# Two fused transformer-like layers on eight cores: the weight-quantizing units spread anew, a new order of work at the joints, a third result buffer, and 28 of 64 expert weight pieces cast to bf16 from memory to memory during the feed-forward stage

## The chip, the cores and the metric

The kernel runs on all 8 cores of one Trainium2 chip, each core on one batch element of 2048 tokens with 1024 features, with no exchange between cores. A core has TensorE (PE; its weight loads are shown as PEld), VectorE (DVE), ScalarE (ACT), GpSimd (POOL) and SyncE (SP), and 16 DMA engines. The time is that of the slowest core in device microseconds. The profile is of one execution, on the slowest core of it. Transfers issued by SyncE run in the hardware queue q1, those issued by GpSimd in the software queue q0.

## The reference

Per batch element x [2048, 1024]:

```
xn = layernorm(x)
s  = causal attention(xn), 16 heads of 64, no output projection
g  = silu(down(silu(gate(xq)) * up(xq)))     xq, h and all weights blockwise fp4 (blocks of 16); width 2816
x1 = x + s * g
xn = layernorm(x1)
z  = xn / rms(xn)
a, c, d = sigmoid(A z + A_b), sigmoid(C z), sigmoid(D z);  b = B z
h_t = a_t * h_(t-1) + d_t * b_t              scan over the tokens
s  = (c * h) out_w + out_b + xn
t  = rms-normalized xn;  top 2 of 8 experts by t gate_w, softmax weights
g  = silu(sum over the two experts of w * (gelu(t W1 + b1) W2 + b2)),  hidden width 2048
out = x1 + s * g
```

The expert weights W1, W2 are 64 pieces [128, 4096] of f32 in memory: 8 for each of 8 experts, 4 of W1 (`w1p`) and 4 of W2 (`w2p`).

## The kernel before

One program text is run by all five engines (`narrative`): each engine issues its own instructions in the order of the text, and `after(engine, token)` puts a wait into that engine's queue, `done_by` makes the token. So the order of the lines sets the order on each engine, the DMA queues of SyncE and GpSimd among them.

**Attention** (0 to 566 us). 8 head pairs, each in 40 steps of one 512-token query block and one 128-token key block (`step`, L677): scores, exponent on ScalarE, product with the values. Between the steps two generators are drained by a cost account. `filler` places the q, k and v projections of the next head pair. `work` (L610) places the 66 weight units (`weights`, L405): each loads 128 rows of a feed-forward weight, quantizes them on VectorE (`quant`, L342, 6.1 us by its account) and writes them back transposed (L424) or to memory. After step n, L688 adds 66 * 6.1 us times the step's share of all weights `wt`, so the units are spread evenly over the steps. `tail` (L571 to L596) normalizes a finished block through PSUM banks 6 and 7.

**Joint.** After the last step `work(1e9)` issues what is left of the units. Then the first three rows of 128 tokens of x are loaded (`load_xr`, L708), normalized on ScalarE (`norm_x`, L715) and quantized (`x_first`, `x_second`).

**Feed-forward** (605 to 1075 us). 16 rows t of 128 tokens. A row has six slices (`gate_up`, L767) of 16 matmuls into one of three pairs of PSUM banks, so slice n may start when `gated` of slice n - 3 has freed its pair; `silu` on ScalarE and `gated` on VectorE; quantization of h in three parts (`h_first`, `h_second`; the second half of each issues a DMA transpose into `hqT`, L762); and the two halves of `down` (L800) for the row before, which wait for all three transposes of that row. The rows t - 2 are mixed with the attention result (`mix_mult`, `mix_add`), and their statistics go over GpSimd in a chain of nine small operations (`row_stats`, L1753 to L1782). The order within a row is written out by hand (L853 to L913).

**Joint with layer 1** (1075 to 1285 us). `chunk(nk, ch)` (L1916) computes one block of 128 features (nk) by 512 tokens (ch): four products d, b, a, c of 8 matmuls, sigmoids on ScalarE, the scan and two products on VectorE. The banks alternate between 0-3 and 4-7. Its weights are scaled on VectorE by `scale_wf` (L1877), one each time `next_weights` is called. Chunks (0..3, 0..3) come before the experts, in that order, the first of them inside the end of the feed-forward stage. With them are interleaved `token_row` (L1897: ScalarE, then VectorE, rows 2n - 2 and 2n - 1 with chunk n), `logits` at n = 4, `ranks` at n = 6. Before them GpSimd is told to load four ring pieces (L2084). After them in the text stand 32 scatters of the token rows by expert (L2100), two ring loads, and after the last chunk two more.

**Experts** (1285 to 1833 us). Per expert `load_xT` (L2113) has SyncE transpose the 576 token slots of the next expert from memory into `xTe`; W1 products (L2167) with gelu, W2 products (L2194) in four blocks of 128 slots and a rest of 64 (L2216). Results are added to the bias into one of two buffers `ost` (L2204), which SyncE stores (L2209). These stores stand behind the transpose in SyncE's queue. Each of the 8 ring buffers is refilled by GpSimd (`load_piece`, L1830, which casts f32 to bf16 on the way) when its last matmul is done: W1 pieces one at a time during the expert, W2 pieces four at once at its end.

**End** (1833 to 2040 us). The other 16 chunks, with `gate_step` (L2297) after each: it sums the two experts' rows fetched by GpSimd's gathers (L2257), and scales weights. TensorE then waits for the output weights and both chunk buffers (L2331) and computes the output rows, three `gate_step`s among the first.

## Time and profile before

| | us |
|---|---|
| median of 3 runs | 2044.89 (2039.22 to 2170.67) |
| the profiled execution | 2042.11 |
| its span on the slowest core (6) | 2040.3 |
| spans of the eight cores | 2012.7 to 2040.3 |
| PE busy in the span | 1735.2 (85%) |
| PEld, DVE, ACT, POOL busy | 889.6, 1136.4, 814.8, 254.0 |
| HBM read, written per core | 285.09 MB, 71.30 MB |
| bubble before the feed-forward stage, on PE | 38.49 |
| bubble before the first expert, on PE | 30.1 |

An engine's busy time counts its instructions, not its waits; a wait is put down to the last thing that released it. The stage is the unit to read: an engine that is busy half of one stage can be what the next one waits for. The granted clock of TensorE is given as a share of 2.4 GHz.

### The profile page before, as it was taken

Reading aid. Unit: us, or ns where it says so; the run is one execution under the profiler, and the core shown is the slowest. Engines: PE = TensorE matmul, PEld = TensorE weight load, DVE = VectorE, ACT = ScalarE, POOL = GpSimd, SP = SyncE. Lnnn points to the kernel's source line nnn. Section 1 sums busy time; section 2 is a strip of 40 time slices with the busy share of each in tenths; the row PEclk is TensorE's granted clock in tenths of the full one; section 3 lists DMA queues with packets and bytes.
Section 4 is the critical chain, followed back from the end, with each engine's and each line's share of the span. In section 5 each row is a group of like instructions: output and inputs, shape, how many; then the busy total and the mean of one; then the engine's idle time right before and its main releaser. Section 6 shows DMA issues by size and latency. Waiting matters only on the chain.

```text
span 2040.3 us, 28438 instructions; the slowest of 8 cores (2012.7 to 2040.3 us)
## 1 busy us (share of the span) xinstructions
PE 1735.2 (85%) x9782; PEld 889.6 (44%) x9920; DVE 1136.4 (56%) x1550; ACT 814.8 (40%) x1146; POOL 254.0 (12%) x400
## 2 busy tenths in 40 slices
PE   2799899998829999999997495799999898999967
PEld 1344444443304444444443142565565466554423
DVE  4457887888858888888885372011000100126878
ACT  3667777777823333333232241211121022117732
POOL 3100000000000011011003044000000000002435
PEclk9899999999959999999999698899999999999989
DMA  9656788655973344444367946859999999958976
GB/s 211 145 116 187 206 181 149 136 125 116 181 170 68 92 127 107 105 118 111 96 154 190 226 171 167 167 117 191 179 195 183 180 173 189 183 134 267 286 205 237
DMA packets 292455, 333.62 MB, mean 164 GB/s; under 512 B 213456, under 2 KB 230096, under 8 KB 284112
## 3 DMA queue, kind: packets, MB, share of 16 engines
q1 hardware_dynamic: 269728, 221.41, 42.7%
q0 software_dynamic: 22144, 110.21, 27.9%
q8 instruction: 84, 1.38, 0.3%
q14 instruction: 67, 0.55, 0.1%
q10 hardware_dynamic: 432, 0.07, 0.0%
HBM read 285.09 MB, written 71.30 MB: 175 GB/s over the span
## 4 chain that ended last, share of the span: by engine, by line
PE 35%; SPq 19%; DVE 17%; DMA 8%; ACT 7%; issue 6%; DVEq 4%; POOL 3%; ACTq 0%; POOLq 0%
SPq L2116 16%; PE psum L560 5%; PE psum L449 5%; PE psum L1927 4%; PE psum L534 3%; PE psum L2167 3%; PE psum L779 3%; PE psum L2194 3%; PE psum L472 2%; DMA e_gb<-os,e_ps 2%; DVE a_bm L375 2%; DVE a_hh L382 2%; DVE a_qb L394 2%; ACT a_qb L386 2%; PE psum L2216 2%
## 5 line engine op out<-in xcount | busy, mean ns | idle before, releaser
L779 PE MATMUL psum<-a_wgu,a_xqT 128*128 128x512 bf16 (+1 forms) x1508 | 310.5, 362 | 59.6 <-issue 38.5
L547 ACT ACTIVATE a_ex<-psum 128x1024 bf16<-128x1024 f32 (+1 forms) x320 | 280.5, 896 | 109.6 <-PE psum L540 56.6
L2204 DVE TENSOR_TENSOR e_ost<-psum,e_b2b 128x512 f32<-128x512 f32 x64 | 42.6, 689 | 464.4 <-PE psum L2194 388.1
L2167 PE MATMUL psum<-e_xTe,e_ring 128*128 128x288 bf16 x2048 | 254.9, 288 | 30.1 <-DMA e_xTe<-xs 30.1
L2177 ACT ACTIVATE e_hTe<-psum,e_b1s 128x576 bf16<-128x576 f32 x128 | 94.7, 740 | 416.2 <-PE psum L2167 416.1
L779 PEld LDWEIGHTS psum<-a_wgu,a_xqT 128*128 128x128 bf16 x1536 | 149.6, 98 | 218.6 <-issue 66.0
L2194 PE MATMUL psum<-e_ring,e_hTe 128*128 128x512 bf16 x1000 | 223.9, 384 | 22.3 <-DMA e_ring<-w2p 18.0
L2167 PEld LDWEIGHTS psum<-e_xTe,e_ring 128*128 128x128 bf16 x2048 | 200.8, 98 | 85.1 <-issue 33.4
L560 PE MATMUL psum<-a_ex,a_vs 128*65 128x512 bf16 (+3 forms) x640 | 176.5, 358 | 20.9 <-ACT a_sT L568 20.8
L449 PE MATMUL psum<-a_xnT,a_wqk 128*128 128x512 bf16 x470 | 138.1, 392 | 46.7 <-DMA a_xnT<-a_xnb 42.8
L2194 PEld LDWEIGHTS psum<-e_ring,e_hTe 128*128 128x128 bf16 x1024 | 100.7, 99 | 144.1 <-issue 27.7
L386 ACT ACTIVATE a_qb<-a_hh,a_kon 128x1024 uint16<-128x1024 uint16 (+1 forms) x48 | 51.7, 1077 | 279.6 <-DVE a_hh L382 279.6
L807 PE MATMUL psum<-a_wdT,a_hqT 128*128 128x512 bf16 x687 | 155.4, 379 | 1.0
L1927 PE MATMUL psum<-e_zT,e_wbp 128*128 128x512 bf16 x501 | 119.8, 398 | 41.1 <-ACT e_gdp L1942 19.6
L534 PE MATMUL psum<-a_qT,a_kT 64*128 64x512 bf16 (+3 forms) x640 | 115.2, 356 | 8.4 <-ACT a_ex L547 6.7
L1927 PE MATMUL psum<-e_zT,e_wbq 128*128 128x512 bf16 x501 | 110.4, 379 | 0.9 <-issue 0.2
L807 PEld LDWEIGHTS psum<-a_wdT,a_hqT 128*128 128x128 bf16 x704 | 68.3, 98 | 81.1 <-issue 3.5
L1927 PEld LDWEIGHTS psum<-e_zT,e_wbp 128*128 128x128 bf16 x512 | 51.4, 102 | 107.9 <-issue 54.5
L449 PEld LDWEIGHTS psum<-a_xnT,a_wqk 128*128 128x128 bf16 x512 | 51.0, 100 | 97.4 <-issue 52.3
L345 DVE TENSOR_REDUCE a_bm<-a_row 128x64 f32<-128x1024 f32 x66 | 80.4, 1219 | 17.9 <-issue 9.0
L366 DVE SCALAR_TENSOR_TENSOR a_qb<-a_qb,a_bm 128x1024 bf16<-128x1024 bf16 x66 | 80.8, 1224 | 5.3 <-issue 0.9
L354 DVE SCALAR_TENSOR_TENSOR a_row<-a_row,a_rc 128x1024 f32<-128x1024 f32 x66 | 80.8, 1224 | 4.5
(179 smaller groups left out, 2099.8 us busy)
## 6 DMA issues: line engine op xcount, KB each, us to landing
e_ring<-w1p POOLq DMA_DIRECT2D x32, 1024.0 KB, 29.8
e_ring<-w2p POOLq DMA_DIRECT2D x32, 1024.0 KB, 18.8
a_row<-wgu SPq DMA_DIRECT2D x44, 512.0 KB, 5.4
os<-e_ost SPq DMA_DIRECT2D x32, 512.0 KB, 3.2
a_row<-wd_flat SPq DMA_DIRECT2D x22, 512.0 KB, 6.1
xs<-a_zero POOLq DMA_DIRECT2D x9, 1024.0 KB, 16.8
a_xt<-x SPq DMA_DIRECT2D x16, 512.0 KB, 7.6
s<-a_so SPq DMA_DIRECT2D x32, 256.0 KB, 3.8
```

Of the source, the lines that this page charges most:

```text
L386: return done_by(A.activation(q.bitcast(U16), hi, AF.Identity, bias=kon[:, 3:4]), p.sed)
L449: inst = T.matmul(pq[b][:], wqk[hp % 2][:, which * D + j * 128:which * D + (j + 1) * 128], xnT[:, j * S + qt * 512:j * S + (qt + 1) * 512] ...
L534: inst = T.matmul(pq[b + hd][:, c:512], kT[hp % 2][e, kc * 128:(kc + 1) * 128], qT[hp % 2][e, qt * 512 + c:(qt + 1) * 512], start=True, st ...
L547: k_ex[n] = done_by(A.activation(pair(ex[n % 3], c, 512, 2, w), pair(pq[2 * (n % 2)], c, 512, 2, w), AF.Exp), p.sed)
L560: inst = T.matmul(pq[4 + hd][0:65, c:512], vs[hp // 2 % 2][:, o:o + 65], ex[n % 3][:, hd * 512 + c:(hd + 1) * 512], start=(kc == 0), stop= ...
L779: inst = T.matmul(pq[b + gu][:, 0:hw], xqT[t % 2][:, j * 128:(j + 1) * 128], wgu[:, o + j * hw:o + (j + 1) * hw], start=(j == 0), stop=(j ...
L807: inst = T.matmul(pq[b][:], hqT[t % 2][:, j * 128:(j + 1) * 128], wdT[:, j * D + half * 512:j * D + (half + 1) * 512], start=(j == 0), sto ...
L1927: inst = T.matmul(bank[:], wb[:, w * D + j * 128: w * D + (j + 1) * 128], zT[:, j * S + ch * 512: j * S + (ch + 1) * 512], start=(j == 0), ...
L2116: k_xT[e] = done_by(Y.dma_start_transpose(out=xTe[e % 2][:].rearrange("p (j c) -> p j c", j=ND), in_=xs_h.ap()[e * CAP:(e + 1) * CAP, :]), ...
L2167: inst = T.matmul(pq[b + n][:, 0:HALF], wp[:, j * 512 + (hc % 4) * 128: j * 512 + (hc % 4 + 1) * 128], xTe[e % 2][:, j * CAP + n * HALF: j ...
L2177: k_bank[b] = k_bank[b + 1] = k_h[e] = done_by(A.activation(hTe[:, hc * CAP:(hc + 1) * CAP].rearrange("p (n c) -> p n c", n=2), two_banks( ...
L2194: inst = T.matmul(pq[b][:], hTe[:, hc * CAP + blk * 128: hc * CAP + (blk + 1) * 128], ring[4 + hc // 4][:, (hc % 4) * D + half * 512: (hc ...
```

## The change

- Attention: the units are spread by a factor for each head pair, `PACE` (1.25, 1.1, 1.08 four times, 0.85, 0.5). The generator `weights` ends with normalizing and quantizing x row 0, and `load_row` goes on with rows of x where the weights end. `load_xr` and `norm_x` move ahead of it.
- Feed-forward: in a row, `silu(t, 0)` comes right after `gate_up(t, 0)`, and `gated(t, 0)` behind `h_first(t - 1, 2)` and ahead of `x_first(t + 1)`. In rows 0 to 13 two calls of `pre_cast` have GpSimd copy one expert piece each from memory to memory, f32 to bf16, waiting for this row's slice 0 or 4 and for the copy before last. In the last row the weights of layer 1 are scaled earlier, three more of them before `down`.
- Joint: chunk (1, 0) goes ahead of (0, 3), with its own carry for the scan; token rows start at chunk 4; the ring pieces are loaded after chunks 3 and 4, within the scatters (at token blocks 6 and 11), and four after the last chunk and the first `xTe` transpose.
- Experts: three buffers `ost`; `load_piece` takes piece k from the copy where k is 9, 11, ... 63.
- End: no `gate_step` after the last chunk but four among the output rows 1 to 4; TensorE waits for each output row's own chunk only.

```diff
@@ -325,10 +325,30 @@
+        k_xr, k_xq, k_xin = {}, {}, {}
+
+        def load_xr(t):
+            if t >= NT or t in k_xr:
+                return
+            r_ = row[(NU + t) % 3]
+            after(Y, k_rfree.get(NU + t - 3))
+            k_xr[t] = done_by(Y.dma_start(out=r_[:], in_=x_h.ap()[t * 128:(t + 1) * 128, :]),
+                              p.rowl[(NU + t) % 3], 16)
+
+        def norm_x(t):
+            if t >= NT:
+                return
+            r_ = row[(NU + t) % 3]
+            after(A, k_xr[t])
+            k_xin[t] = done_by(A.activation(r_[:], r_[:], AF.Identity,
+                                            bias=c0[:, t:t + 1], scale=rstd[:, t:t + 1]),
+                               p.sed)
+
         k_rl, k_rfree, k_qout = {}, {}, {}
...
             if u >= NU:
+                load_xr(u - NU)
                 return
@@ -425,6 +445,16 @@
                     k_ws[s].append(k_qfree[n])
+            norm_x(0)
+            n = nq[0]
+            nq[0] += 1
+            k_rfree[NU], k = yield from quant(row[NU % 3][:], qb[n % 3][:], 64, k_xin[0],
+                                              k_qfree.get(n - 3))
+            load_xr(3)
+            after(Y, k)
+            k_xq[0] = k_qfree[n] = done_by(Y.dma_start_transpose(
+                out=xqT[0][:].rearrange("p (j c) -> p j c", j=ND), in_=qb[n % 3][:]),
+                p.qbo[n % 3], 16)
@@ -597,7 +627,8 @@
         wt = [0.35 + shape(n)[1] / 512 for n in range(NS)]
-        wsum = sum(wt)
+        PACE = (1.25, 1.1, 1.08, 1.08, 1.08, 1.08, 0.85, 0.5)
+        psum_ = sum(wt[n] * PACE[STEPS[n][0]] for n in range(4, NS))
@@ -685,7 +715,7 @@
             if n >= 4:
-                work(NU * 6.1 * wt[n] / (wsum - WHEAD))
+                work(NU * 6.1 * wt[n] * PACE[hp] / psum_)
             if last and qt == 3:
@@ -845,28 +856,23 @@
-        for t in range(3):
-            load_xr(t)
-        norm_x(0)
-        x_first(0)
         norm_x(1)
-        x_second(0)
         for t in range(NT):
             end = t == NT - 1
+            gate_up(t, 0)
+            silu(t, 0)
             if prev:
                 h_first(t - 1, 2)
-            gate_up(t, 0)
             if t >= 2:
...
                 l1.first_weights(*(k_rfree[NU + t - i] for i in range(3)))
+            gated(t, 0)
             x_first(t + 1)
...
             gate_up(t, 1)
-            silu(t, 0)
-            gated(t, 0)
             norm_x(t + 2)
@@ -887,14 +893,18 @@
             gated(t, 3)
+            if t < 14:
+                l1.pre_cast(k_gu[t, 0])
+            if end:
+                l1.scale_first(2, k_gu[t, 3])
             gate_up(t, 4)
...
             if end:
+                l1.scale_first(3, None)
                 l1.z_transpose(2)
-                l1.scale_first(2, k_gu[t, 3])
             if prev:
@@ -906,6 +916,8 @@
                 down(t - 1, 1)
+            if t < 14:
+                l1.pre_cast(k_gu[t, 4])
             silu(t, 5)
@@ -914,8 +926,8 @@
         l1.z_row(l - 2, gg[(l - 2) % 2][:])
+        l1.scale_first(4, None)
         h_second(l, 2)
-        l1.scale_first(4, None)
         l1.z_transpose(3)
@@ -923,6 +935,7 @@
         load_sx(l)
+        l1.scale_first(7, None)
         down(l, 0)
@@ -1600,6 +1613,8 @@
 K0 = 4
+NPRE = 28
+PRE = {9 + 2 * i: i for i in range(NPRE)}
@@ -1680,7 +1696,7 @@
     b2b = [place(f"b2b{i}", [128, D], F32, qa + (20 + 4 * i) * KB) for i in range(2)]
-    ost = [place(f"ost{i}", [128, D], F32, qa + (28 + 4 * i) * KB) for i in range(2)]
+    ost = [place(f"ost{i}", [128, D], F32, wa + (156, 160, 57)[i] * KB) for i in range(3)]
     b2c = place("b2c", [128, 512], F32, qa + 36 * KB)
@@ -1823,6 +1839,18 @@
+        k_pre = {}
+
+        def pre_cast(k_when):
+            n = len(k_pre)
+            if n >= NPRE:
+                return
+            k = 9 + 2 * n
+            e, i = k // 8, k % 8
+            s_ = w1_h.ap()[e, i] if i < 4 else w2_h.ap()[e, i - 4]
+            after(G, k_when, k_pre.get(n - 2))
+            k_pre[n] = done_by(G.dma_start(out=dram["wpre"].ap()[n], in_=s_), p.pre[n % 2], 16)
+
         piece_tok = {}
@@ -1837,6 +1865,9 @@
             s_ = w1_h.ap()[e, i] if i < 4 else w2_h.ap()[e, i - 4]
+            if k in PRE:
+                s_ = dram["wpre"].ap()[PRE[k]]
+                after(G, k_pre[PRE[k]])
             piece_tok[k] = done_by(G.dma_start(out=ring[i][:], in_=s_), sem, 16)
@@ -1949,11 +1980,17 @@
                     after(V, k_g["a"][r])
-                    init = zcol[:] if ch == 0 else carry[0]
+                    init = zcol[:] if ch == 0 else carry[nk]
                     V.tensor_tensor_scan(gs["b"][r][:], gs["a"][r][:], gs["b"][r][:],
                                          init, ALU.mult, ALU.add)
-                    carry[0] = gs["b"][r][:, 511:512]
+                    carry[nk] = gs["b"][r][:, 511:512]
                     V.drain()
+                    if nk == 0 and ch == 2:
+                        carry[nk] = cry[:, 0:1]
+                        V.tensor_copy(cry[:, 0:1], gs["b"][r][:, 511:512])
+                    if nk == 1 and ch == 0:
+                        carry[nk] = cry[:, 1:2]
+                        V.tensor_copy(cry[:, 1:2], gs["b"][r][:, 511:512])
                 else:
@@ -2081,28 +2118,36 @@
             after(G, l1.k_gateup, l1.k_down)
-            for i in range(4):
-                load_piece()
+            order = [(0, 0), (0, 1), (0, 2), (1, 0), (0, 3)]
+            order += [(nk, ch) for nk in range(1, K0) for ch in range(nk == 1, 4)]
+            k_ch = {}
             for n in range(1, 4 * K0):
-                chunk(n // 4, n % 4, g1st)
-                next_weights()
+                chunk(*order[n], g1st)
+                k_ch[n] = k_hT[n % 2]
                 if n == 4:
...
                     ranks()
-                token_row(2 * n - 2)
-                token_row(2 * n - 1)
+                if n == 1 or n >= 4:
+                    next_weights()
+                if n >= 4:
+                    token_row(2 * n - 8)
+                    token_row(2 * n - 7)
             last_slot = G.to_reg(SLOTS - 1)
+            after(G, k_ch[3])
+            load_piece()
+            after(G, k_ch[4])
+            load_piece()
             after(G, r_.k_pos, l1.k_fill)
                 after(G, k_t[tc])
+                if tc in (6, 11):
+                    load_piece()
                 for ps in (ps1, ps2):
...
                         bounds_check=last_slot, oob_is_err=False), p.scs, 16)
-            for i in range(2):
-                load_piece()
             k_first = k_hT[(n_ch[0] - 1) % 2]
@@ -2146,8 +2191,8 @@
             load_b2c(0)
-            after(G, k_first)
-            for i in range(2):
+            after(G, k_first, k_xT[0])
+            for i in range(4):
                 load_piece()
@@ -2185,8 +2230,8 @@
                 for blk in range(NFULL):
-                    o_ = ost[ost_n[0] % 2]
-                    k_o_free = k_o.get(ost_n[0] - 2)
+                    o_ = ost[ost_n[0] % 3]
+                    k_o_free = k_o.get(ost_n[0] - 3)
                     for half in range(2):
@@ -2207,7 +2252,7 @@
                     k_o[ost_n[0]] = done_by(Y.dma_start(
-                        out=os_h.ap()[s0:s0 + 128, :], in_=o_[:]), p.oss[ost_n[0] % 2], 16)
+                        out=os_h.ap()[s0:s0 + 128, :], in_=o_[:]), p.oss[ost_n[0] % 3], 16)
                     ost_n[0] += 1
@@ -2236,7 +2281,7 @@
             k_moe = k_mm
-            k_oall = [k_o[ost_n[0] - 2], k_o[ost_n[0] - 1], *k_r[NE - 1]]
+            k_oall = [*(k_o[ost_n[0] - i] for i in range(1, 4)), *k_r[NE - 1]]
@@ -2310,6 +2355,7 @@
+            k_last = {}
             ow_h = dram["outwT"].ap().rearrange("(j p) n -> p j n", p=128)
@@ -2320,7 +2366,9 @@
                     chunk(nk, ch, g2nd)
-                    gate_step()
+                    k_last[ch] = k_hT[(n_ch[0] - 1) % 2]
+                    if (nk, ch) != (ND - 1, 3):
+                        gate_step()
             k_ab = ab_free[ND - 1]
@@ -2328,7 +2376,7 @@
             k_st = {}
-            after(T, k_ow, k_hT[0], k_hT[1], l1.k_cast)
+            after(T, k_ow, l1.k_cast)
             def load_x(tc):
@@ -2341,7 +2389,7 @@
                 load_x(tc + 3)
-                if tc < 3:
+                if 1 <= tc <= 4:
                     gate_step()
@@ -2349,7 +2397,7 @@
                     b = 4 + (tc % 2) * 2 + half
-                    after(T, k_ps.get(b), k_mm2.get(b), k_bank.get(b))
+                    after(T, k_ps.get(b), k_mm2.get(b), k_bank.get(b), k_last[tc // 4])
                     T.matmul(pq[b][:], ones[:], obr[:, half * 512:(half + 1) * 512],
```

Left out: the declarations of semaphores and of the memory tensor `wpre` [28, 128, 4096] in bf16, the names that are no longer used, and the removal of `load_xr` and `norm_x` at their old place.

## Rows read from the trace of the kernel before

**Rows 1.** Windows by stage: length, busy us of five engines, clock, DMA share.
```profile
566.00:605.00 39.00, 0.51 (x8) 0.51 (x8) 24.37 (x34) 4.64 (x4) 2.17 (x8) 0.51 0.81 182
605.00:1075.00 470.00, 447.93 (x2154) 213.61 (x2197) 393.68 (x535) 156.49 (x215) 40.64 (x117) 1.00 0.44 109
1075.00:1285.00 210.00, 133.31 (x705) 60.05 (x716) 97.79 (x139) 59.98 (x77) 61.22 (x71) 0.83 0.73 190
1285.00:1833.00 548.00, 510.23 (x3302) 319.26 (x3328) 52.29 (x75) 96.03 (x129) 29.60 (x56) 0.98 0.88 172
1833.00:2040.00 207.00, 175.87 (x790) 78.58 (x800) 158.86 (x148) 109.78 (x193) 84.28 (x51) 0.94 0.79 246
```

**Rows 2.** Timeline at the attention-to-feed-forward joint: start, us, engine, line.
```profile
565.71 0.68 PE L578 MATMUL psum<-a_identf,a_sT 65*128 65x65 f32 x8 [1.42 <-ACT a_sT L568]
...
581.83 1.23 DVE L366 SCALAR_TENSOR_TENSOR a_qb<-a_qb,a_bm 128x1024 bf16<-128x1024 bf16 x1
...
592.26 1.24 ACT L720 ACTIVATE a_row<-a_row,a_c,a_rstd 128x1024 f32<-128x1024 f32 x1 [26.80 <-DMA a_row<-x]
...
604.89 5.45 PE L779 MATMUL psum<-a_wgu,a_xqT 128*128 128x512 bf16 x18 [38.49 <-issue]
```

**Rows 3.** Timeline in the feed-forward stage, across one row of 128 tokens.
```profile
783.42 1.23 DVE L382 SCALAR_TENSOR_TENSOR a_row<-a_row,a_rc 128x1024 f32<-128x1024 f32 x1
...
784.99 0.96 DVE L394 SCALAR_TENSOR_TENSOR a_qb<-a_qb,a_bm 128x768 bf16<-128x768 bf16 x1
...
790.82 4.91 PE L807 MATMUL psum<-a_wdT,a_hqT 128*128 128x512 bf16 x21
...
811.34 0.19 POOL L1781 TENSOR_TENSOR e_c<-e_c,e_kon 128x1 f32<-128x1 f32 x1
...
813.25 1.23 DVE L382 SCALAR_TENSOR_TENSOR a_row<-a_row,a_rc 128x1024 f32<-128x1024 f32 x1
```

**Rows 4.** DMA queue and issues, feed-forward, 813 to 843 us.
```profile
q1 hardware_dynamic: 4688, 3.34, 41.9%
...
a_hqT<-a_qb SPq DMA_TRANSPOSE x3, 3.1
```

**Rows 5.** DMA issues, attention, 275 to 285 us, software queue busy.
```profile
a_wgu<-a_qb SPq DMA_TRANSPOSE x1, 20.5
```

**Rows 6.** DMA queue, experts, 1310 to 1350 us: packets, MB, share.
```profile
q0 software_dynamic: 333, 2.33, 33.1%
```

**Rows 7.** TensorE's waits, 1075 to 1285 us: total, times, longest.
```profile
PE psum L2167 <- DMA e_xTe<-xs: 30.1, 1, 30.1
PE psum L1927 <- ACT e_gdp L1942: 19.6, 1, 19.6
PE psum L1927 <- DVE e_wbp L1877: 10.4, 2, 6.0
PE psum L1927 <- DMA e_zT<-e_zb: 7.8, 1, 7.8
```

**Rows 8.** Timeline, GpSimd, first and last of 32 scatters.
```profile
1198.73 1.11 POOL L2100 DMA_INDIRECT xs<-e_tall,e_ps  x1 [80.85 <-DVE e_ps L2069]
...
1249.56 0.97 POOL L2100 DMA_INDIRECT xs<-e_tall,e_ps  x1 [0.30 <-issue]
```

**Rows 9.** The eight transposes of the experts' inputs.
```profile
DMA to landing us min/median/max: 8.8/57.4/59.5
```

**Rows 10.** TensorE's waits in the expert stage.
```profile
PE psum L2194 <- DMA e_ring<-w2p: 18.0, 6, 3.8
PE psum L2216 <- DVE e_ost L2204: 15.4, 6, 4.5
```

**Rows 11.** Timeline, TensorE, last expert to the output.
```profile
1768.90 31.53 PE L2167 MATMUL psum<-e_xTe,e_ring 128*128 128x288 bf16 x256
...
1833.64 111.13 PE L1927 MATMUL psum<-e_zT,e_wbq 128*128 128x512 bf16 x501 [0.16 <-issue]
1960.59 0.59 PE L2353 MATMUL psum<-e_obr,e_ones 128*128 128x512 bf16 x1 [15.82 <-DVE e_hT L1960]
```

26 lines of the change are left out of this document (6 added, 20 removed).

## The prediction

> **What bounds the kernel now.** I read the table of stages first, then for each stage the waits of TensorE, then the timeline around the longest of them. TensorE is the busy engine in every long stage [rows 1]: it works 447.9 of 470 us in the feed-forward stage and 510.2 of 548 us in the expert stage. So a change there can win the idle remainder at most, 22 and 38 us. The large holes are elsewhere. Between attention and feed-forward TensorE works 0.5 of 39 us. Between feed-forward and experts it works 133.3 of 210 us, and its granted clock averages 0.83, so part of that busy time is matmuls at the lower of its two levels. The profiled execution took 2042.1 us around a span of 2040.3; the median of the three runs is 2044.9. My sum is made against 2042.1, 2.8 us (0.1%) under that median. About 2% is what a measurement of this kernel tells from no change: under 2004 is faster, over 2086 is slower.
>
> **Part 1, attention to feed-forward.** Today TensorE has done attention at 566.4, VectorE is still quantizing weights until 583.1 (581.83 + 1.23), then the first x row is loaded, normalized from 592.26, and used at 604.89 [rows 2]. The change thins out the weight units in the last two head pairs (factors 0.85 and 0.5), so that VectorE is not late, and makes the first x row the 67th unit, already loaded. What stays is the chain from normalizing to first matmul, 604.89 - 592.26 = 12.6 us. It can start about when TensorE ends attention, as ScalarE copies the last sums, 565.7: 565.7 + 12.6 = 578.3, **27 us earlier**. What hides the units moved forward is VectorE's idle time in head pairs 1 to 5. If that cover fails, attention grows by the excess; the x row can be late by VectorE's lag, 17 us as today. Bounds: 10 to 30 us gained. I take 27, since the units are only moved and the total is the same. The three loads of x rows are issued in slots of SyncE's queue where it issues row loads today, and cost nothing new.
>
> **Part 2, the order in a feed-forward row.** A row takes 29.83 us (783.42 to 813.25) [rows 3]. The idle 22.1 us over 15 to 16 rows is 1.4 per row, leaving 28.4 of matmuls. It comes from slice 3 waiting for a PSUM pair that `gated(t, 0)` frees after three quantization steps on VectorE. Moving `gated` up removes that wait. But `h_second` of the previous row's last part now comes later on VectorE by one `gated`, and `down(t-1, 0)` waits for its transpose. Today that step ends at 785.95, its transpose lands 3.1 us later [rows 3, 4] at 789.1, and `down` starts at 790.82: 1.7 us of slack, which the shift uses up. Alone I would give the new order 1.0 us a row, 16 us in all; bounds 0 and 22.
>
> **Part 3, the 28 memory-to-memory casts, two in each of rows 0 to 13.** The nearest price is a ring load, which casts the same piece into SBUF: 2.33 MB written take 33.1% of 40 us on all 16 engines, 5.7 us for one 1 MB piece (2 MB read) [rows 6]. The copy writes that 1 MB to memory too. If bytes in memory count alike, 3/2 of 5.7 is 8.5 us. Two a row are 11.4 to 17 us, beside the 12.6 us (41.9% of 30) of the row's own transfers [rows 4]: 24 to 30 us of 29.8. So there is hardly any room, and it matters when they run. GpSimd reaches the second cast of a row only after the row statistics, which end at 811.5 [rows 3], about 6 us after the next row's first slice starts (`down` at 790.82, less four slices of 3.5 and 1.1 of waiting, plus a row of 29.8: 805.6); that slice's end has by then released the next cast as well. Both run together until some 18 to 24 us into the row. The transpose of the previous row's last part is issued near 10 us and is needed at 13.9 (four slices of 16 matmuls; 32 take 111.13 / 16 = 6.95 us [rows 11]). A transpose of this kind took 20.5 us while the software queue was busy, against 3.1 here [rows 4, 5]. So it lands with the casts, and `down` waits 4 to 10 us. A longer row lets the second cast go earlier, which takes back about half. I take 4 us: a row of 28.2 + 4 = 32.2, 2.4 more than today, in 14 rows **33 us lost**. Ends: 16 us gained, if the transposes slip through, and 80 lost. GpSimd's own issue of a cast is half a microsecond and hidden by its idle time. The waits put on GpSimd (matmuls of this row, and the cast before last) hold only the row statistics, which are needed a row later.
>
> Of the bytes: the Trainium skill, HBM Reference, Specifications, gives about 358 GB/s per core when both cores of a pair stream. The trace's ring loads agree, 2.1 MB read in 5.7 us being 368 GB/s. By that page a copy of 3.15 MB costs 8.8 us, an estimate, and two of them with the row's own 12.6 us fill the row; with 6 us of waiting instead of 4 the sum would end at 1988.
>
> **Part 4, feed-forward to experts.** (a) The four ring loads leave the place where they were ahead of SyncE's loads of the token rows; ScalarE no longer sits in a token row while TensorE waits for its banks: 19.6 us [rows 7]. What could be late next are the token rows themselves, moved three chunks back; two per chunk at 6.95 us come faster than four scatters. (b) Chunk (1, 0) is put ahead of (0, 3), which waited 7.8 us for the last transposed rows; a wait of some 2.5 us for a PSUM bank takes its place: 5.3 us. (c) Weights scaled earlier: 10.4 us of waiting become about 4, as VectorE's work there is only moved: 6.4 us. (d) The bubble before the first expert, 30.1 us. The scatters start after the ranks, at the same chunk as before, and take 51.8 us (1198.73 to 1250.53) [rows 8], less than the nine chunks left (62.6 us) even with two ring loads among them. The transpose after them stood behind four ring loads; of the eight, the one without ring loads beside it landed in 8.8 us [rows 9]. With the second four ring loads held until it has landed, the bubble is about 8: 22 us. (e) With fewer stops, about 4 us of half-clock matmuls come back. Sum 19.6 + 5.3 + 6.4 + 22 + 4 = **57 us gained**; bounds 30 and 70. The two small copies of the carry lie in VectorE's idle time.
>
> **Part 5, experts.** An expert without a ring wait or a transpose beside it takes 1833.64 - 1768.90 = 64.7 us [rows 11]. Eight are 518; 520 with the first one partly at the low clock. Against 548 that is **28 us gained**. It needs both waits gone: 15.4 us behind result buffers and 18.0 behind ring pieces [rows 10]. The third buffer takes the first away: the remaining evictions are wanted only an expert later. For the second, from expert 1 on every other piece is read as bf16: half the bytes from memory; 4 of 8 pieces at between half and all of 5.7 us save 0 to 11 us of DMA per expert. I take about 9, which frees the 3 us per expert that were missing. The transposes (57.4 us in the queue, rows 9) shorten with the ring loads. Bounds 12 and 32. For the first expert the last four pieces come only when it starts, and are needed some 35 us later, as with the others today; up to 3 us.
>
> **Part 6, the end.** TensorE waits 15.8 us for the last chunk [rows 11], and now may start the first output rows earlier. But VectorE has the same instructions in line and works 158.9 of the stage's 207 us [rows 1], its pauses being waits for gathers that come no sooner, so I count 3 us, with bounds of -3 and 10.
>
> **Sum.** 2042.1 - 27 + 33 - 57 - 28 - 3 = **1960 us**.
>
> **Rivals.** *Casts hidden.* The transposes' small packets get between the casts'; the row becomes 28.8 us. Then instead of +33 it is -16: **1911 us**. For it: DMA share is only 0.44 in that stage [rows 1]. Against it: the 20.5 us transpose. *Slower than before: the casts starve the row.* Every transpose in the row waits like the one in rows 5: issued at 10 us it lands at 30, `down` waits 16.4 us, the row takes 44.6, and 14 rows cost 207 us instead of 33: **2134 us**. It decides from a row of 41 us (159 us lost, 2086) on. Against it: the casts take 17 us a row at the outside, and the queue has pauses. *Experts stay bound by transfers.* SyncE's transposes and ring loads keep their pace, as bf16 pieces cost a packet as much as before; the experts gain only 4 us: **1984 us**. *The bubble stays.* The scatters start later by what token rows and ring loads put in their way, and only half of part 4 comes: **1988 us**. That the copies are not made or not used is no rival: two calls in each of 14 rows make 28, and the table maps odd pieces 9 to 63 to them.
>
> The Trainium skill, DMA: Bandwidth & Descriptors, section on queues, rings and completion order, says that each engine alternates between its queues packet by packet. By that rule a small transpose packet waits for one large cast packet each time, so both the first rival and the second are possible.
>
> **Numbers.** Forecast 0.44 with its own range 1935 to 1986; casts hidden 0.22; experts bound 0.14; bubble stays 0.12; starved 0.08. The likeliest gives 1960. The range for 8 in 10 runs from 1908 to 2010: it takes in the casts hidden and both smaller rivals, with 22 us above them for two together. Faster by over 2% is all but the starved case and some of two together: 0.83. Within 2%: 0.11, a starved row of 36 to 41 us or several misses. Slower: 0.06.
>
> **What would show it.** Right: TensorE's first feed-forward matmul near 578; feed-forward rows of about 32 us in rows 0 to 13 and 29 in the last two, with TensorE waiting at the first `down` for the transpose of the last part; the hole before the first expert about 8 us; experts of 64.7 us with no wait on ring or result buffers. Wrong: attention longer than 566 us; rows of 29 us or over 36; transposes of the experts' inputs that still take 55 us; scatters that end after the last chunk. The forecast as a whole fails if the feed-forward stage grows by more than 80 us or shrinks.

## The result: about 1% slower, and the profile after

The changed kernel takes 2073.07 us (median of 20 runs), the kernel before 2054.82 us in 20 runs beside it. In some executions, whatever the kernel, cores show a lower granted clock and the time is longer: the medians here are over all runs, while ratios and verdicts leave those runs out, and where too few are left the text says "no verdict". The ratio is 1.0095, with a 95% interval of 1.0053 to 1.0137: slower, but by less than the 2% from which on a change counts. The forecast was 1960 us, clearly faster. It was wrong.

In the profiled execution of the changed kernel core 6 ran some 100 us longer than most others, nearly all of it in the experts, so I read core 1, and beside it core 1 of the kernel before (span 2029.4 us); the rows ahead of the prediction are core 6 of that kernel. I use three lengths throughout: **F**, first feed-forward matmul to the end of the last `down`; **J**, from there to the first expert matmul; **E**, first matmul of expert 0 to the end of expert 7's last. Numbers given for a kernel are medians over its 8 cores.

The stage table of core 1 after (columns as in [rows 1]; lines: attention, seam, feed-forward, joint, experts, end; the feed-forward line ends at 1140, where all but the last row's `down` is done):

```profile
core 1: us, PE busy (x) PEld busy (x) DVE busy (x) ACT busy (x) POOL busy (x), PEclk, DMA share, GB/s
0.00:568.40 568.40, 473.59 (x2880) 218.17 (x2880) 423.69 (x640) 389.10 (x530) 35.12 (x97) 0.98 0.68 166
568.40:581.00 12.60, 0.00 (x0) 0.00 (x1) 6.66 (x11) 1.32 (x2) 0.00 (x0) 0.50 1.06 242
581.00:1140.00 559.00, 471.19 (x2196) 219.00 (x2197) 398.74 (x538) 160.53 (x215) 54.13 (x153) 0.93 0.75 143
1140.00:1299.00 159.00, 131.04 (x718) 59.66 (x717) 97.19 (x141) 59.12 (x77) 62.82 (x68) 0.90 0.81 227
1299.00:1837.30 538.30, 505.44 (x3329) 314.07 (x3328) 53.72 (x75) 95.99 (x129) 31.70 (x60) 0.98 0.83 183
1837.30:2042.80 205.50, 178.98 (x802) 78.87 (x800) 160.29 (x148) 109.69 (x193) 84.50 (x51) 0.95 0.78 247
```

The feed-forward line of [rows 1] is 470 us at a granted clock of 1.00 and a DMA share of 0.44. It is now 559 us, at 0.93 and 0.75. The joint went from 210 to 159 us, the end stayed at 205.5 (core 1 before has 205.5 too).

TensorE's longest waits over the whole kernel, core 1 after (total, times, longest):

```profile
PE psum L818 <- DMA a_hqT<-a_qb: 93.2, 14, 18.5
...
PE psum L2239 <- DMA e_ring<-w2p: 21.5, 1, 21.5
...
PE psum L790 <- DMA a_xqT<-a_qb: 13.0, 2, 12.7
...
PE psum L2212 <- DMA e_xTe<-xs: 9.8, 1, 9.8
```

`down` (line 818) waits 93.2 us for its transposed gate row: 81.9 us in 13 rows, and 11.3 us once more behind the last row; the kernel before has 1.1 us of this wait on core 1. The waits of [rows 7] are gone but for the first transposed input, 9.8 us where 30.1 stood.

The clock adds to it. Groups of the feed-forward stage (busy us, mean ns of one, idle time before and what ended it), core 1 after, and below them the same two of the kernel before:

```profile
L790 PE MATMUL psum<-a_wgu,a_xqT 128*128 128x512 bf16 (+1 forms) x1536 | 313.5, 364 | 18.5 <-DMA a_xqT<-a_qb 13.0 <-DVE a_hh L809 5.0 <-issue 0.6
L818 PE MATMUL psum<-a_wdT,a_hqT 128*128 128x512 bf16 x704 | 177.7, 414 | 93.2 <-DMA a_hqT<-a_qb 93.2
```

```profile
L779 PE MATMUL psum<-a_wgu,a_xqT 128*128 128x512 bf16 (+1 forms) x1536 | 314.2, 364 | 53.9 <-DVE a_row L382 36.8 <-DVE a_hh L798 17.1
L807 PE MATMUL psum<-a_wdT,a_hqT 128*128 128x512 bf16 x704 | 157.0, 379 | 1.1 <-DMA a_hqT<-a_qb 1.1
```

The 704 `down` matmuls waited 93.2 us and also took 177.7 us where they took 157.0: behind 11 of the 13 stalls inside the rows the 22 matmuls took 6.4 to 6.8 us instead of 4.91, partly at the lower of the two levels (from 994.77 to 1001.34 us, the burst shown below, the granted clock averages 0.74, in the 5 us behind it 1.00). Together +92.1 (wait), +20.7 (clock), -12.1 (the wait on `a_hh` that the new order removes), -4.3 (the wait for scaled weights in the last row, 5.9 and now 1.6) = +96.4. Core 1's F grew by just that, from 494.9 to 591.4 us.

One such row, TensorE, core 1 after:

```profile
957.40 6.48 PE L818 MATMUL psum<-a_wdT,a_hqT 128*128 128x512 bf16 x22 [3.87 <-DMA a_hqT<-a_qb]
...
968.92 4.91 PE L818 MATMUL psum<-a_wdT,a_hqT 128*128 128x512 bf16 x22
...
994.77 6.57 PE L818 MATMUL psum<-a_wdT,a_hqT 128*128 128x512 bf16 x22 [7.13 <-DMA a_hqT<-a_qb]
...
1006.38 4.91 PE L818 MATMUL psum<-a_wdT,a_hqT 128*128 128x512 bf16 x22
```

The waiting bursts take 6.48 and 6.57 us, the others 4.91. What came before 994.77 stands in the queues of GpSimd and SyncE:

```profile
975.32 0.56 POOL L1852 DMA_DIRECT2D wpre<-w1p  x1 [0.34 <-issue]
977.87 0.51 POOL L1852 DMA_DIRECT2D wpre<-w2p  x1 [1.99 <-PE psum L790]
```

```profile
984.13 1.59 SPq L773 DMA_TRANSPOSE a_hqT<-a_qb  x1
985.97 0.36 SPq L1806 DMA_DIRECT2D zr<-e_zb  x1
986.49 7.14 SPq L755 DMA_TRANSPOSE a_xqT<-a_qb  x1
993.93 8.64 SPq L773 DMA_TRANSPOSE a_hqT<-a_qb  x2
```

Two copies are issued 2.5 us apart. Six us later SyncE issues the transpose that `down` waits for, at 984.13. TensorE goes on at 994.77: the transpose had landed after 10.5 us, where [rows 4] has 3.1. The next transpose, of an x row, kept SyncE's queue 7.14 us; the median of these is 1.3. How long the two transposes of gate rows in these us took (shortest, median, longest), core 1 after:

```profile
DMA to landing us min/median/max: 3.6/7.1/10.5
```

The DMA view of 974 to 996 us, core 1 after (queue: packets, MB, share; then issue: count, KB, median us to landing):

```profile
q1 hardware_dynamic: 2867, 2.13, 37.3%
...
q0 software_dynamic: 96, 2.10, 63.7%
...
wpre<-w1p POOLq DMA_DIRECT2D x1, 1024.0 KB, 11.9
wpre<-w2p POOLq DMA_DIRECT2D x1, 1024.0 KB, 15.0
...
a_hqT<-a_qb SPq DMA_TRANSPOSE x2, 7.1
a_xqT<-a_qb SPq DMA_TRANSPOSE x1, 9.8
```

The second copy was issued at 977.87 and took 15.0 us, to 992.9; the transpose lands 1.7 us after it. So it does not slip through, it comes out about when the copies do.

The software queue has only 96 packets here, 6 for each of 16 engines, at 63.7% of 22 us: 2.3 us each. The Trainium skill, DMA: Bandwidth & Descriptors, section on queues, rings and completion order, has each engine alternate between its queues a packet at a time. By that rule a transpose lets one copy packet through for each packet of its own and is done at about the time when the copies run out; the trace agrees, with landings at 992.9 and 994.6.

Expert 0, TensorE, core 1 after:

```profile
1298.81 5.60 PE L2212 MATMUL psum<-e_xTe,e_ring 128*128 128x288 bf16 x32 [9.83 <-DMA e_xTe<-xs]
1304.77 27.60 PE L2212 MATMUL psum<-e_xTe,e_ring 128*128 128x288 bf16 x224 [0.35 <-ACT e_hTe L2222]
1353.84 29.11 PE L2239 MATMUL psum<-e_ring,e_hTe 128*128 128x512 bf16 x128 [21.47 <-DMA e_ring<-w2p]
1382.89 3.64 PE L2261 MATMUL psum<-e_ring,e_hTe 128*64 128x512 bf16 x32
1386.46 5.81 PE L2212 MATMUL psum<-e_xTe,e_ring 128*128 128x288 bf16 x46
```

It takes 87.7 us (1298.81 to 1386.46) with 21.47 us of waiting for a W2 piece; the seven behind it take 64.3 to 64.5 each. The DMA view of these us:

```profile
e_ring<-w2p POOLq DMA_DIRECT2D x4, 1024.0 KB, 46.3
...
e_xTe<-xs SPq DMA_TRANSPOSE x1, 74.0
```

Its four W2 pieces were issued at 1298.90 together with the transposed input of expert 1, and took 46.3 us.

### The profile page after: what moved, and what is told of

It is laid out like the page before. It is cut to its first block, busy times and chain, and to the rows that moved or that the text cites. A ratio compares the mean times of both kernels' runs of the same rounds, so it can differ in the third digit from the quotient of the medians.

```text
span 2139.7 us, 28534 instructions; the slowest of 8 cores (2026.7 to 2139.7 us)
## 1 busy us (share of the span) xinstructions
PE 1764.0 (82%) x9782; PEld 894.7 (42%) x9920; DVE 1140.8 (53%) x1553; ACT 817.4 (38%) x1145; POOL 264.7 (12%) x428
## 4 chain that ended last, share of the span: by engine, by line
PE 62%; DMA 9%; DVE 7%; another core or an unknown queue 5%; ACT 5%; SPq 4%; issue 4%; DVEq 2%; POOL 2%; ACTq 0%; POOLq 0%
PE psum L2212 12%; PE psum L2239 10%; PE psum L818 8%; DMA a_hqT<-a_qb 6%; PE psum L1958 6%; PE psum L790 5%; PE psum L590 5%; PE psum L479 4%; PE psum L564 3%; PE psum L502 2%; PE psum L2404 2%; SPq L708 2%; PE psum L2261 1%; DVE a_bm L395 1%
## 5 line engine op out<-in xcount | busy, mean ns | idle before, releaser
L2212 PE MATMUL psum<-e_xTe,e_ring 128*128 128x288 bf16 x2048 | 260.9, 292 | 98.9 <-DMA e_xTe<-xs 98.9
L818 PE MATMUL psum<-a_wdT,a_hqT 128*128 128x512 bf16 x687 | 186.4, 433 | 94.3 <-DMA a_hqT<-a_qb 93.4
L590 PE MATMUL psum<-a_ex,a_vs 128*65 128x512 bf16 (+3 forms) x640 | 177.0, 359 | 20.9 <-ACT a_sT L598 20.8
L818 PEld LDWEIGHTS psum<-a_wdT,a_hqT 128*128 128x128 bf16 x704 | 75.1, 108 | 200.2 <-issue 141.2
L809 DVE TENSOR_TENSOR a_hh<-a_hh,psum 128x512 f32<-128x512 f32 x96 | 61.6, 642 | 123.8 <-ACT a_hh L802 119.8
L406 ACT ACTIVATE a_qb<-a_hh,a_kon 128x1024 uint16<-128x1024 uint16 (+1 forms) x48 | 51.6, 1075 | 175.7 <-DVE a_hh L402 175.7
L1958 PE MATMUL psum<-e_zT,e_wbp 128*128 128x512 bf16 x501 | 112.8, 383 | 3.1 <-DVE e_wbp L1908 2.1
L802 ACT ACTIVATE a_hh<-psum 128x512 f32<-128x512 f32 x96 | 51.1, 551 | 161.7 <-PE psum L790 161.7
## 6 DMA issues: line engine op xcount, KB each, us to landing
wpre<-w1p POOLq DMA_DIRECT2D x14, 1024.0 KB, 12.3
```

The costliest lines, as they stand in the source:

```text
L590: inst = T.matmul(pq[4 + hd][0:65, c:512], vs[hp // 2 % 2][:, o:o + 65], ex[n % 3][:, hd * 512 + c:(hd + 1) * 512], start=(kc == 0), stop= ...
L818: inst = T.matmul(pq[b][:], hqT[t % 2][:, j * 128:(j + 1) * 128], wdT[:, j * D + half * 512:j * D + (half + 1) * 512], start=(j == 0), sto ...
L1958: inst = T.matmul(bank[:], wb[:, w * D + j * 128: w * D + (j + 1) * 128], zT[:, j * S + ch * 512: j * S + (ch + 1) * 512], start=(j == 0), ...
L2212: inst = T.matmul(pq[b + n][:, 0:HALF], wp[:, j * 512 + (hc % 4) * 128: j * 512 + (hc % 4 + 1) * 128], xTe[e % 2][:, j * CAP + n * HALF: j ...
```

## The experiments

The medians over the cores, in us; "`down` waits" is the total of its waits for a transposed row, "range" the lowest and highest core:

| kernel | first FFN matmul | F | J | E (range) | `down` waits | ratio to before |
|---|---|---|---|---|---|---|
| before | 601 | 496 | 181 | 549 (537 to 554) | 1 | 1 |
| after | 581 | 599 | 126 | 530 (517 to 631) | 91 | 1.0095 |
| e1 no copies | 580 | 510 | 126 | 534 (529 to 588) | 28 | 0.981 |
| e2 copies alone | 603 | 554 | 182 | 518 (517 to 518) | 57 | 1.014 |
| e3 copies after transpose | 582 | 520 | 124 | 542 (518 to 555) | 34 | 0.974 |
| e4 pieces early | 581 | 509 | 139 | 584 (521 to 783) | 28 | no verdict |
| e5 = e3, W2 pieces first | 580 | 528 | 126 | 517 (517 to 518) | 34 | 0.958 |
| e6 = e1, old row order | 580 | 498 | 128 | 542 (526 to 574) | 7 | 0.965 |
| e7 = e5, old row order | 581 | 500 | 125 | 517 (517 to 519) | 12 | 0.949 |
| e8 third buffer alone | 600 | 496 | 180 | 534 (528 to 537) | 1 | no verdict |
| e9 one copy in flight | 580 | 586 | 124 | 534 (517 to 561) | 81 | 1.009 |
| e10 14 copies | 580 | 532 | 126 | 526 (518 to 569) | 41 | 0.974 |
| e11 = e7, flat pace | 594 | 504 | 127 | 517 (517 to 518) | 12 | 0.956 |
| e12 = after, old row order | 580 | 557 | 126 | 532 (515 to 682) | 67 | no verdict |
| e13 = e7, no copies | 580 | 498 | 126 | 534 (530 to 537) | 8 | 0.958 |
| e14 = e7, two buffers | 582 | 500 | 124 | 518 (517 to 519) | 12 | 0.951 |
| e15 = e7 again | 580 | 506 | 126 | 517 (517 to 518) | 12 | 0.952 |

Each ratio has a 95% interval of about 0.004 to 0.012 either side; those on which something rests are given below. Against the limit of 2%, e1, e2 and e3 are unclear, the changed kernel and e9 count as unchanged, and the others with a ratio are faster. Kernels e1 to e4, e5 to e8, e9 to e12 and e13 to e15 were each run together on one chip; between these groups the stage lengths compare better than the totals.

**Do the copies cost it, or the order?** First the copies are left out of the changed kernel:

```diff
-NPRE = 28
+NPRE = 0
```

> The changed kernel without its 28 copies: every ring piece is again transposed in f32 from memory. Theory A (the copies cost the gain): the feed-forward stage, 559 us in the changed kernel and 470 in the kernel before, falls to about 455, because `down` no longer waits for its transposed gate row; rows of about 29 us. The experts go back to the width of f32 pieces: 66 to 68 us each if the ring's transposes set their pace, 64.5 if not. Total about 1950, 5% under the kernel before. Theory B (the new order inside a row makes `down` come too early for its transpose, whatever else the queues do): the waits of `down` stay at 3 us or more, the stage stays over 500 us, total over 2010.

Measured: 2012.01 us, 0.9809 of the kernel before (0.9688 to 0.9931). F falls from 599 to 510 us, so in this kernel the copies cost **89 us**. But F does not fall to 496 or below, and `down` still waits 28 us: the new order costs something by itself. Theory A stands on the copies and missed the size of the rest (2012, not 1950); two of Theory B's signs, waits of `down` over 3 us and a total over 2010, came true as well.

Then the copies alone go into the kernel before (`pre_cast`, its two calls a row, and the ring reading `wpre`, as in the change):

> The kernel before with only the 28 copies and the ring reading what they wrote. Theory A: the same 80 to 100 us more in the feed-forward stage (550 to 570 us), with `down` or its successors waiting for a transposed row behind the copies; total 2110 to 2140. Theory B (the old order, with its gate-up work between the gate row's transpose and its use, covers the copies): the stage grows by 30 us at most, total at most 2080.

Measured: 2074.09 us, 1.0136 (1.0069 to 1.0203), as slow as the whole change. F is 554, so the copies cost 58 us in the old order: under Theory A's 80 to 100, well over B's 30. The total is on B's side (at most 2080), because the experts gained: E is 517 or 518 on all eight cores, 31 us better, and that with two result buffers. Core 6 shows no wait on a buffer or a ring piece in the whole stage:

```profile
PE psum L2188 <- DMA e_xTe<-xs: 29.0, 1, 29.0
PE psum L2215 <- ACT e_hTe L2198: 10.5, 6, 1.8
PE psum L2215 <- issue: 3.8, 2, 1.9
PE psum L2188 <- ACT e_hTe L2198: 0.2, 1, 0.2
PE psum L1948 <- issue: 0.2, 1, 0.2
```

**Place or amount?** Both copies of a row are issued once the previous row's last transpose has landed:

```diff
-                l1.pre_cast(k_gu[t, 0])
+                for _ in range(2):
+                    l1.pre_cast(k_hT[t - 1, 2] if prev else k_gu[t, 2])
...
-            if t < 14:
-                l1.pre_cast(k_gu[t, 4])
```

> The changed kernel, the two copies of a row issued only once the previous row's transposed gate row is in use, so that they start behind that transpose and not ahead of it. Theory A1 (place: a transpose issued while a copy is in flight is late): the waits of `down` mostly go, rows fall from 35.3 to 30 or 31 us, the stage to 475 to 490, total about 1985. Theory A2 (amount: 28 copies and the weights' own traffic are too much for the queues wherever they stand): rows stay at 34 us or more, total 2040 or more, with another wait in place of the one removed.

Measured: 1991.24 us, 0.9738 (0.9658 to 0.9818). F is 520, 10 us over the version without copies where it was 89: Theory A1. The queues are busier than in the changed kernel, not emptier. The window 605 to 1075 us, core 1, of the changed kernel and of this one:

```profile
605.00:1075.00 470.00, 384.32 (x1776) 177.36 (x1774) 337.05 (x458) 135.34 (x180) 46.45 (x131) 0.92 0.76 145
```

```profile
605.00:1075.00 470.00, 440.48 (x2124) 208.06 (x2124) 386.86 (x527) 151.78 (x207) 56.04 (x151) 0.99 0.86 169
```

DMA share 0.86 against 0.76, and TensorE works 440 us of 470 against 384. The amount was never too much. Nor did the copies stop delaying transposes: they delay others. Median us from issue to landing of the transposes of a gate row's three parts, rows 1 to 12:

| | part 0 | part 1 | part 2 |
|---|---|---|---|
| e1 no copies, core 2 | 3.0 | 3.1 | 4.2 |
| after, core 1 | 3.1 | 3.1 | 7.5 |
| e3, core 1 | 13.6 | 7.4 | 5.4 |

`down` needs all three, but it comes right behind part 2; parts 0 and 1 have most of a row to land in. The same 28 MB hurt only ahead of the transpose that is wanted at once.

Two further cuts at the same question. The copies stay where they are, but each waits for the one before:

```diff
-            after(G, k_when, k_pre.get(n - 2))
+            after(G, k_when, k_pre.get(n - 1))
```

> The changed kernel, each copy issued only once the one before it has landed (before: once the one before that has). Theory A (two copies in flight at once, 2.5 us apart at the head of a row, hold up the transposes of SyncE's queue): the waits of `down` fall from 92 us to 50 or less, the feed-forward stage from 598 us (to the last `down`) to 555 or less, total 2030 or less. Theory B (where the pair starts decides, not how many are in flight; in line the pair takes 20 us and so still lies over the transposes): waits of 80 us or more, total as the changed kernel or above.

Measured: 2067.06 us, 1.0086 (1.0046 to 1.0127); `down` waits 81 us, F is 586. Theory A is wrong: two in flight or two in line, they cover the same transpose. On core 1 one row's pair lands in 9.4 and 9.9 us, the second issued at 875.6, and the transpose of part 2, issued at 878.7, takes 9.3. And with the first of a row's two calls of `pre_cast` left out, and `NPRE = 14`, so that the other call makes one copy in each of the 14 rows:

> The changed kernel with 14 copies in place of 28: the first of each row's two is left out, the second stays where it is. Theory A (it is the pair that hurts): waits of `down` near those without copies (25 us), stage of 515 to 530 us, experts 1 to 3 at 64.4 us and the rest at 66 to 68, total about 1980. Theory B (each copy costs its share, by the bytes): half of the 88 us, a stage of about 554 us, total about 2015.

Measured: 2004.09 us, 0.9743 (0.969 to 0.9795). F is 532: 14 copies cost 22 us, 28 cost 89. F is near Theory A's 515 to 530 and far from B's 554; the total lies between the two, since one core's experts took 569. The two copies of a row are far from additive: on core 1 a single copy lands in 9.4 to 9.8 us in the three rows from 872 to 945 us, and the transpose of part 2 takes 4.3 to 6.5 where the pair made it 7.7 to 10.7 in the two rows of the same stretch.

**The order in a row.** The version without copies, with the old order at its head:

```diff
-            silu(t, 0)
             if prev:
                 h_first(t - 1, 2)
+            gate_up(t, 0)
...
-            gated(t, 0)
             x_first(t + 1)
...
             gate_up(t, 1)
+            silu(t, 0)
+            gated(t, 0)
```

> The version without copies, with the old order at the head of a feed-forward row: the third part of the gate row is cut before the first gate-up group, and the first silu after the second. Theory A (the new order costs 14 us, because the transpose is issued a gate-up group later and `down` waits 1.9 us a row for it): the waits of `down` fall from 27 us to about 1, the end of the last `down` comes 12 to 15 us earlier, total about 12 us under the version without copies. Theory B (the new order is neutral, and what is 14 us longer there comes from the start of the joint that is folded in): the same stage length as without copies, 508 to 513 us.

Measured: 1977.45 us, 0.9647 (0.9572 to 0.9722). F is 13 us under that of e1 (510 to 498), Theory A. The totals differ by 35 us, but they are of two chips and their intervals overlap, and e1 had one core with experts of 588; the 13 us of F are what the order is charged with here. One row of each: DVE's last step, SyncE's issue, and the `down` that needs it. New order, core 2:

```profile
978.83 0.96 DVE L414 SCALAR_TENSOR_TENSOR a_qb<-a_qb,a_bm 128x768 bf16<-128x768 bf16 x1
...
979.87 1.21 SPq L773 DMA_TRANSPOSE a_hqT<-a_qb  x1
...
982.75 4.91 PE L818 MATMUL psum<-a_wdT,a_hqT 128*128 128x512 bf16 x22 [1.15 <-DMA a_hqT<-a_qb]
```

Old order, core 4:

```profile
970.61 0.96 DVE L414 SCALAR_TENSOR_TENSOR a_qb<-a_qb,a_bm 128x768 bf16<-128x768 bf16 x1
...
971.64 1.21 SPq L773 DMA_TRANSPOSE a_hqT<-a_qb  x1
...
976.43 4.91 PE L818 MATMUL psum<-a_wdT,a_hqT 128*128 128x512 bf16 x22
```

From issue to `down` it was 4.8 us (971.64 to 976.43), and the transpose needs 3.1: 1.7 of slack, what the prediction had read. In the new order `down` could have started 1.15 us before 982.75, 1.7 us after the issue: the slack is overdrawn, by 0.9 to 1.9 us in 13 rows of this core. The mended wait on `a_hh`, 12 us, is bought with these: by the times of the `down` bursts a row takes 29.9 us (622.65 to 1041.78, 14 rows) where the same kernel with the old order has 29.5 (622.45 to 1034.81, core 4) and the kernel before 29.6 (641.48 to 1056.02, core 1). Between these two cores the order costs 6.8 us in the rows and 3.7 ahead of the first `down`.

One wait needs neither this order nor the copies. The last `down` of the stage, core 1 of the kernel before, and core 2 of a version with the old order and no copies (e13, below):

```profile
1085.90 9.66 PE L807 MATMUL psum<-a_wdT,a_hqT 128*128 128x512 bf16 x44
```

```profile
1064.39 11.05 PE L818 MATMUL psum<-a_wdT,a_hqT 128*128 128x512 bf16 x44 [7.41 <-DMA a_hqT<-a_qb]
```

Before, TensorE had waited 5.9 us a little earlier, for scaled weights; the change scales them earlier, and most of that wait has passed on to the last transpose. From the first `down` of the row before to the end of the last `down` it takes 43.0 us (from 1032.41) where it took 39.5 (from 1056.02), and 47.1 in the changed kernel with its copies (from 1125.30, core 1). No run takes this part of the change out.

Copies where the change puts them, with the old order:

> The changed kernel with the old order at the head of a row and the copies where it has them. Theory A (copies and order multiply: the old order leaves about 5 us more between the transpose and its use): the stage takes 497 us without copies and 57 more with them, about 550, total about 2000 and so faster than the kernel before. Theory B (they add up, 88 for the copies in either order): about 585 us, total 2040 or more.

In the profiled execution F is 557 (538 to 563 over the cores), as Theory A has it: copies cost 59 us here, 58 in the kernel before, and 89 with the new order. Core 4 alone shows E of 682, and the total has no verdict.

**Expert 0.** First attempt, in the version without copies: the pieces are issued earlier, inside the scatter blocks.

```diff
-                if tc in (6, 11):
+                if tc in (4, 8):
+                    load_piece()
+                if tc in (12, 13):
+                    after(G, k_t[NT - 1])
                     load_piece()
```

> The changed kernel without copies, and with the first ring pieces of expert 0 issued inside the scatter blocks, two only behind the first transposed token tile. Theory A: the wait of about 20 us for a W2 piece inside expert 0 mostly goes, so that this runs 12 to 20 us under the version without copies. Theory B (the pieces and the scatters and gathers use the same engines, so that what is moved early delays the joint by as much): the same time as the version without copies, with a longer joint.

A miss. J grew from 126 to 139 us (138 to 141 over the cores), as Theory B says, and single cores waited long for transposed inputs (240 us on core 1, where their landing took 88.9 us at the median of the seven behind the first). Its runs took 2132 us and more, with no verdict on the total, and why those transposes took so long stays open.

Second attempt, on the version with copies after the transpose: not the pieces earlier, but expert 1's input later.

```diff
+                if e == 0:
+                    after(Y, *(piece_tok[4 + q] for q in range(4)))
                 load_xT(e + 1)
```

> The version with both copies behind the transpose, and the transposed input of expert 1 issued only once the four W2 pieces of expert 0 have landed (it was issued together with them). Theory A (the eight-fold transpose ahead of the pieces delays them): the wait for a W2 piece inside expert 0, 10 to 37 us on six of the eight cores of the version without this edit, falls under 5 us on every core; the expert stage takes 518 us everywhere, total 1965 to 1975. Theory B (the pieces are late because the joint is now too short for them, whatever stands beside them): the wait stays at 10 us or more, or expert 1 waits for its input instead; total 1985 or more.

Measured: 1968.12 us, 0.9578 (0.9494 to 0.9661). E is 517 or 518 on all eight cores, 542 at the median without the edit: Theory A. Core 2, DMA views of the start of the experts, without the edit and with it:

```profile
e_ring<-w2p POOLq DMA_DIRECT2D x4, 1024.0 KB, 60.5
...
e_xTe<-xs SPq DMA_TRANSPOSE x1, 87.7
```

```profile
e_ring<-w2p POOLq DMA_DIRECT2D x4, 1024.0 KB, 20.9
...
e_xTe<-xs SPq DMA_TRANSPOSE x1, 21.2
```

One after the other they take 20.9 and 21.2 us; together they took 60.5 and 87.7. In line both come early enough; together the W2 pieces do not.

**All mends together.** Copies after the transpose, old row order, W2 pieces first:

> The changed kernel with three mends: both copies behind the transpose, the old order at the head of a row, and the input of expert 1 behind the W2 pieces. Theory A: stage of about 505 us to the last `down` (520 with the new order), experts 518 us, total 1950 to 1960, 4.5 to 5% under the kernel before. Theory B (with the old order `down` comes at the same time as the copies whichever side they stand on): no gain over the version with the new order, total 1970 or more.

Measured: **1944.0 us, 0.9492** (0.9407 to 0.9576). Theory A. Repeated on another chip:

> The version with all mends once more, beside the two others on one chip. Expected: 1940 to 1950, 5% under the kernel before, no core with experts over 520 us. Against that: the result of its first run came from that chip, and a second gives 1960 or more.

1943.92 us, 0.9518 (0.9471 to 0.9566). It beats both kernels. F spread more this time (499 to 527): core 3 waited 29 us within F for transposed x rows, and cores 4 and 5 worked the end of the stage at a lower granted clock (0.81 from 1000 to 1080 us on core 5). Neither is explained.

**What each part is worth, taken out of the mended version.** The pace table:

```diff
-        PACE = (1.25, 1.1, 1.08, 1.08, 1.08, 1.08, 0.85, 0.5)
+        PACE = (1.0,) * 8
```

> The version with all three mends, with the pace table of the attention stage set to 1 throughout, so that only the unit pulled forward to the end of that stage is left of that part. Theory A (the gap at the seam went because the first row's transposed input is made early, not because of the pace): the first feed-forward matmul still starts near 580 us, total unchanged within 0.5%. Theory B (the pace is what made the room): it starts 10 us later or more, total 10 us or more above.

Measured: 1956.8 us, 0.9562 (0.9518 to 0.9606); the first feed-forward matmul comes at 594 instead of 581. Theory B: of the 20 us won at the seam, about 13 are the pace. That the rest is the early first row is what is left over; no run takes that out by itself.

The copies:

> The version with all mends, without the copies: what the copies still bring once they stand behind the transpose. Theory A (they pay in the experts, where f32 pieces keep some cores at 66 to 68 us an expert): stage about 497 us, experts 520 to 545, total 10 to 20 us above the mended version with copies, 1955 to 1965. Theory B (with the W2 pieces in time and a third buffer the f32 ring keeps up, so that the copies are for nothing): experts 518, total equal to the mended version with copies or 3 us under it.

Measured: 1955.47 us, 0.9579 (0.9512 to 0.9645), 12 us over its neighbour e15, with overlapping intervals; the stages tell it more clearly. Theory A: well placed, the copies cost 2 to 8 us in F (498 against 500 and 506) and win 17 in E (534 against 517), by removing short waits for f32 pieces. Core 2, waits from 1200 us on:

```profile
PE psum L2241 <- DMA e_ring<-w2p: 14.5, 5, 3.9
PE psum L2214 <- DMA e_xTe<-xs: 11.7, 1, 11.7
```

The third buffer:

> The version with all mends, with two result buffers as in the kernel before. Theory A (with the lighter ring traffic the second buffer is free in time, as it was in the kernel before with copies alone): no waits on a result buffer, experts 517 to 519 us, the same total within 0.3%. Theory B (the third buffer is needed in its own right): waits of 10 us or more, experts 525 to 530.

Measured: 1942.78 us, 0.9505 (0.9439 to 0.9572), E 518. Theory A: beside the copies the third buffer does nothing. Put alone into the kernel before:

> The kernel before with only the third result buffer. Theory A (without copies the ring's f32 pieces set the pace, so that the buffer's 15 us of waits go over into ring waits): experts 537 to 554 us become 535 to 550, total within 8 us of the kernel before. Theory B (the buffer's waits were the bound): experts fall to about 520, total 2025.

The two runs that can be compared took 2024.93 and 2026.57 us, too few for a verdict; the profiled one has E of 534 where the kernel before has 549. Between the two theories: 15 us come, and ring waits of 15 to 24 us stay. So the buffer frees the experts in part, the copies free them wholly, and the two gains do not add.

## Why the prediction was wrong, point by point

**Part 1, attention to feed-forward, -27.** The first matmul came at 581.0 where 604.9 stood on the core of the rows [rows 2], 24 us earlier, 20 at the median. Right in kind, 3 to 7 high: on core 1 the first x row is normalized from 567.25, 1.6 us later than forecast, and the chain from there to the first matmul took 13.8 us, not 12.6.

**Part 2, the new order, -1.0 a row alone, -1.6 inside the sum (28.2 where 29.8 stood).** Failed, with the wrong sign: +13 us in F. The prediction worked out that the 1.7 us of slack before `down` would be used up, and then gave the order a gain all the same, as if only the copies could overdraw it. The order overdraws it by itself, by 0.9 to 1.9 us a row (e1).

**Part 3, the copies, +33 with the order in it.** **This is the step that failed**, by its size. Those 33 were 14 x 4 = 56 for the copies less 22 for the order; measured, it is 89 and 13. The mechanism was the one described: two copies run together near the head of a row, the last part's transpose lands with them, `down` waits for it. Its times were read well, too. In the row shown above the first slice starts at 973.67; the transpose is issued 10.5 us into the row (forecast: near 10), is needed at 14.0 (13.9), and the second copy lands at 19.2 (18 to 24). What failed is the size made of it. First, the waits inside the rows were 2 to 11 us, and 18.5 in the first, where the transposes of parts 0 and 1 took 31.9 and 25.5 us: 81.9 over 13 rows, 6.3 each. That is inside the stated 4 to 10, but 4 were taken, on the argument that a longer row lets the second copy go early enough to take back half. It goes when GpSimd reaches it, and mostly still lies over the transpose. Second, the clock, which stood in no term of part 3, took another 21 us. Third, the 22 us set against this for the order did not come. The net of 103 us in F at the median is above the upper end of 80, too.

**Part 4, the joint, -57.** Right in J, which fell by 55 us (181 to 126) in the changed kernel and by 53 to 57 in every variant of it but e4. The wait for the first input is 9.8 us where 8 were forecast, and the 19.6, 10.4 and 7.8 us of [rows 7] are gone. But J begins behind the last `down`, and piece (c) counted weights scaled earlier as a gain without the last transpose in its sum: 3.5 us are lost there without copies, 7.5 with them. No run took the pieces (a) to (e) apart, so how the 55 split is only argued.

**Part 5, the experts, -28.** Right on experts 1 to 7: 64.4 us each where 64.7 were forecast. Wrong on expert 0, for which "up to 3 us" were allowed and 21.5 came on core 1, up to 33 on core 7. The prediction moved the ring loads behind the first transpose and saw that they could be late, but not that the next transpose starts with them. So E gained 19 us at the median, 5 on core 1. And it gave the credit to both parts; the copies alone gain all of it (e2, e14).

**Part 6, the end, -3.** Nothing came: 205.5 us before and after. Within the stated bounds, without effect on the verdict.

On core 1 the parts add up. Seam -19.6 (600.65 to 581.03), F +96.4, J -58.0, E -5.4, end 0: +13.4, which is what the spans differ by. The forecast was -82 (-27, +33, -57, -28, -3). Of the 95 us between them 63 are in F, 23 in the experts, 7 at the seam and 3 at the end, and J gives 1 back: F decides. Its 96.4 are 68.0 in the 14 rows between the first and the last burst of `down` (642.75 to 1125.30, before 641.48 to 1056.02), 20.9 ahead of them and 7.5 behind. Without the miss in F this core would have ended 50 us (2.5%) earlier than before.

**The rivals.** None of them was it. "Casts hidden" is refuted as the change stood, and comes true within 3 to 10 us once they are moved (e3, e7). "Casts starve the row" had the right direction and somewhat over a third of its size in the rows: they were 35.3 us (642.75 to 1066.80, 12 rows), not 44.6. "Experts stay bound" and "the bubble stays" did not happen. The range of 1908 to 2010 missed 2073 since no case was worked out between rows of 32.2 and 44.6 us, although the upper bound of part 3, 80 us lost or rows of 35.5, lay there.
